# Attention beside a mixture of experts on eight cores: stacked queries and keys made on TensorE, heads as 32-partition tiles, and another order of expert units

## The edit

The trip through memory is gone. TensorE multiplies the rotated queries and keys by 0/1 matrices, which puts head h of a group on partitions 32h to 32h + 23 (three parts of eight rows), with the maxima in row 24; ScalarE copies the result out of PSUM. A head's products then run over 24 or 25 rows of its own 32-partition tile, two heads at a time, into two banks. VectorE reduces both heads in one instruction and negates. The turned maxima go through the bank of the maximum products. The values share the bank of the turns. Eight expert units (16 halves) stand ahead of the pause of the experts, four of them ahead of the first attention step; the down products follow their unit by seven units, not three. The third load of experts has a buffer of its own and no wait, and stands with the load of the down weights ahead of that of Wo. The routing of the first tile is mixed with the first expert halves; it finds the best four with match_replace instead of comparisons and an index. Token rows are read and written two adjacent ones for each partition. The warm-up products in the loop are gone.

```diff
-BACK = 8
-PVLAG = 2
-FIRST_HALVES = {-3: 0, -2: 1, -1: 2, 2: 3}
-PAUSE = 6
-QM_SLOTS = 2 * GROUPS
+LAG = 9
+PV_STEP = LAG + 4
+FIRST = -8
+PAUSE_AT, PAUSE = 8, 8
 WIDE_SLOTS = 2
-WARM_ROUTING = 12, 7
-WARM_STEPS = {4: 6, 8: 6}
 WARM = 7
-ROUTE_PARTS = 10
-ROUTE_GATE = 7
-ROUTING = 19
-ROUTE_STEP = 6
+ROUTE_PARTS = 8
+ROUTING = 16
+ROUTE_STEP = 16
+TAKEN = -3.0e38
+NEVER = 3.0e38
 SPLIT_LEAD = 3
-CHUNK_WAIT = 1
-Y_WAIT = 7
-CHAIN = 6
+CHAIN = 8
+WEIGHT_LAG = 6
+DOWN_LAG = 7
+Y_WAIT = 5
+W_STEPS = (0, 35)
+SELECT_STEP = 2
...
+def selections():
+    out = np.zeros((TILE, 2, 2, P), np.float32)
+    for n, rounded in enumerate(((0, 1), (0, 2))):
+        for part in range(PARTS):
+            for h in range(GH):
+                for d in range(HD):
+                    out[h * HD + d, n, 0 if part in rounded else 1, h * TILE + part * HD + d] = 1.0
+    return np.tile(out.reshape(TILE, 4 * P), (GROUPS, 1))
...
     def half(s):
-        return s - PAUSE + len(FIRST_HALVES) if s >= PAUSE else FIRST_HALVES.get(s, NONE)
+        if s < PAUSE_AT:
+            return s - FIRST
+        return s - FIRST - PAUSE if s >= PAUSE_AT + PAUSE else NONE
     def turns_at(s):
         q, uses = half(s), []
         uses += [("w", i) for i in range(NT) if W_STEPS[i] == s]
...
+        if 0 <= s - SELECT_STEP < 2 * GROUPS:
+            uses.append(("select", s - SELECT_STEP))
+        c, r = divmod(s - PV_STEP, 8)
+        if r == 5 and 0 <= c < AU // 2:
             uses.append(("out", c))
-        c, r = divmod(s - (8 + BACK + PVLAG) - 3, 8)
-        if c % 2 == 1 and r == 0 and 0 <= c < AU // 2:
+        if r == 6 and c % 2 == 1 and 0 <= c < AU // 2:
             uses.append(("back", c // 2))
-        c, r = divmod(s - (8 + BACK + PVLAG) - 4, 8)
-        if c % 2 == 1 and r == 0 and 0 <= c < AU // 2:
+        if r == 7 and c % 2 == 1 and 0 <= c < AU // 2:
             uses.append(("wo", c // 2))
...
+        GB, UB = ps("gate_bank"), ps("up_bank")
+        MXP, SCP = ps("max_banks", 2 * T), ps("score_banks", 2 * T)
+        YB, MB = ps("y_bank"), ps("misc_bank")
+        XB, VB = (GB, UB), (YB, MB, GB)
+        QKB = (MXP[:, 0:T], MXP[:, T:2 * T], SCP[:, 0:T], SCP[:, T:2 * T])
...
             load_experts(0)
             sp.dma_start(rbias[:, :], router_b.rearrange("(a c) -> a c", a=1).broadcast_to([P, E])).then_inc(small_in, 16)
             load_experts(1)
+            sp.dma_start(wd[:, :, :], moe_w[:, 2, :, :]).then_inc(wd_in, 16)
+            load_experts(2)
             sp.dma_start(woT[:, :], wo_w).then_inc(small_in, 16)
...
+            def misc_free(use):
+                wait(pe, misc_used, misc[use])
+                before = sum(step_of["out", c] < step_of[use] for c in range(AU // 2))
+                if use[0] == "out":
+                    pe.wait_ge(ot_done, use[1] + 1)
+                else:
+                    wait(pe, ot_done, before)
...
+            def select_group(n, g, out, stop_only):
+                r = head_rows(g, TILE)
+                if not stop_only:
+                    return pe.matmul(out, sel[r, n, 0, :], qk1[r, n, :], start=True, stop=False)
+                return pe.matmul(out, sel[r, n, 1, :], qk2[r, n, :], start=False, stop=True)
+            def select_first(n):
+                if n == 0:
+                    pe.wait_ge(sel_ready, 1)
+                pe.wait_ge(qk1_done, n + 1)
+                for f, banks in enumerate((MXP, SCP)):
+                    if n:
+                        pe.wait_ge(sel_used, f + 1)
+                    else:
+                        pe.wait_ge(rope_done, 2 * (f + 1))
+                    for second in range(2):
+                        if second and f == 0:
+                            pe.wait_ge(qk2_done, n + 1)
+                        for e in range(2):
+                            last = select_group(n, 2 * f + e, banks[:, e * T:(e + 1) * T], second)
+                    last.then_inc(sel_done, 1)
+            def select_late(k):
+                n, g = divmod(k, GROUPS)
+                pe.wait_ge(qk2_done, 2 + n + 1)
+                select_group(n, g, MB[:, :], 0)
+                return select_group(n, g, MB[:, :], 1)
+            def maxima(a):
+                u, hp = divmod(a, 2)
                 b, g = divmod(u, GROUPS)
...
+                i, j = divmod(b, NB)
+                if hp == 0:
+                    if i:
+                        pe.wait_ge(misc_used, misc["select", GROUPS + g] + 1)
+                    else:
+                        pe.wait_ge(sel_used, 4)
+                if a == 0:
                     pe.wait_ge(late_done, 4)
-                wait(pe, mx_used, s if s >= BACK else s - 3)
+                wait(pe, mx_used, a)
+                if hp == 0:
+                    wait(pe, mt_used, u)
                 for q in range(QB):
-                    last = pe.matmul(bank_of_max(s)[:, q * L:(q + 1) * L], QM[0:STACK, u % QM_SLOTS, h, q * P:(q + 1) * P],
-                                     KS[b][0:STACK, g, :], start=True, stop=True)
+                    for e in range(2):
+                        r = head_rows(2 * hp + e, STACK)
+                        last = pe.matmul(MXP[:, e * T + q * L:e * T + (q + 1) * L], QS[r, i, g, j * L + q * P:j * L + (q + 1) * P],
+                                         KS[r, i, g, j * L:(j + 1) * L], start=True, stop=True)
                 last.then_inc(mx_done, 1)
-            def scores(k):
-                u, kb, hp = k // 4, (k // 2) % 2, k % 2
+            def scores(a):
+                u, hp = divmod(a, 2)
                 b, g = divmod(u, GROUPS)
-                if k % 4 == 0:
+                i, j = divmod(b, NB)
+                if hp == 0:
                     pe.wait_ge(m_in[u % 2], 16 * (u // 2 + 1))
...
+                wait(pe, p_done, a)
+                for kb in range(QB):
+                    for e in range(2):
+                        r = head_rows(2 * hp + e, ROWS)
+                        last = pe.matmul(SCP[:, e * T + kb * L:e * T + (kb + 1) * L], KS[r, i, g, j * L + kb * P:j * L + (kb + 1) * P],
+                                         QS[r, i, g, j * L:(j + 1) * L], start=True, stop=True)
+                last.then_inc(s_done, 1)
+            def values(u):
                 b, g = divmod(u, GROUPS)
-                if k == 0:
+                if u == 0:
                     pe.wait_ge(v_ready, 3)
                     pe.wait_ge(v_ones, 1)
...
+                if u % 2 == 0:
+                    before = sum(step_of[use] < PV_STEP + 4 * u for use in misc)
+                    wait(pe, misc_used, before)
+                pe.wait_ge(p_done, 2 * u + 2)
+                for kb in range(QB):
+                    for j in range(GH):
+                        last = pe.matmul(MB[TILE * j:TILE * j + TILE, (g % 2) * L:(g % 2 + 1) * L], V[:, b * QB + kb, GH * g + j, :],
+                                         PT[:, (2 * u + j // 2) % 4, (j % 2) * T + kb * L:(j % 2) * T + (kb + 1) * L],
+                                         start=(kb == 0), stop=(kb == QB - 1))
                 last.then_inc(pv_done, 1)
             def turn_max(u):
-                pe.wait_ge(mx_used, 4 * (u + 1))
-                return pe.transpose(MB[0:GH * QB, 0:P], MX[:, u % 2].rearrange("p h q -> p (h q)"), ident)
+                pe.wait_ge(mx_used, 2 * (u + 1))
+                pe.transpose(MXP[0:GH * QB, 0:P], MX[:, u % 2].rearrange("p h q -> p (h q)"), ident).then_inc(mt_done, 1)
...
             project(0, 0)
             project(0, 1)
             values_in()
-            project(1, 0)
-            project(1, 1)
+            select_first(0)
             for s in STEPS:
                 q = half(s)
...
+                if s % 4 == 3 and 0 <= s // 4 < AU:
+                    turn_max(s // 4)
                 if 0 <= q < 2 * MU:
                     (up if q % 2 else gate)(q // 2)
+                if q == 0:
+                    select_first(1)
                 if q in (1, 2):
...
+                    project(1, q - 1)
+                if s % 2 == 0 and 0 <= s // 2 < AP:
+                    maxima(s // 2)
+                a, r = divmod(s - LAG, 2)
+                if r == 0 and 0 <= a < AP:
+                    scores(a)
                 for use in turns_at(s):
                     turn(use, TURNS[use[0]])
                 m = q // 2 - DOWN_LAG
                 if q % 2 == 0 and 0 <= m < MU:
                     down(m)
...
+                u, r = divmod(s - PV_STEP, 4)
+                if r == 0 and 0 <= u < AU:
+                    values(u)
...
+            def keep_selected(n, f):
+                act.wait_ge(sel_done, 2 * n + f + 1)
+                place = (KS, QS)[n][:, 0, 2 * f:2 * f + 2, :].rearrange("p g t -> p (g t)")
+                src = (MXP, SCP)[f][:, :]
+                if n:
+                    act.activation(place, src, ACT.Copy).then_inc(sel_used, 1)
+                else:
+                    act.activation(place, src, ACT.Identity, bias=tab[:, C_ONE:C_ONE + 1]).then_inc(sel_used, 1)
...
```

(135 more changed lines are left out.)

217 lines of the change are left out of this document (72 added, 145 removed).

## The program it belongs to

```python
xn = layernorm(x)                                  # x: (32, 256, 128)
q, k, v = (xn @ W.T + b for each of Wq, Wk, Wv)    # 16 heads of 8
q, k = rope(q), rope(k)
attn = softmax(q @ k.T / sqrt(8)) @ v
scores = sigmoid(xn @ router_weight.T)             # 32 experts, 4 groups
# the best 2 groups by the sum of their 2 highest (scores + bias), then the best 4 experts in them
w = scores[best4] / sum(scores[best4]) * 2.5
mixed = sum over best4 of w * (down_e @ (silu(gate_e @ xn) * (up_e @ xn)))
shared = shared_down @ (silu(shared_gate @ xn) * (shared_up @ xn))
y = x + attn @ Wo.T + bo + mixed + shared
```

## The kernel as it stood

| | |
|---|---|
| time, median of 3 (lowest to highest) | 207.31 us (206.24 to 208.89) |
| the profiled execution's own time | 207.28 us |
| its span on the core shown, the slowest | 205.7 us |
| busy: TensorE / VectorE / ScalarE / GpSimd | 169.3 / 134.8 / 82.9 / 71.1 us |
| granted TensorE clock, 40 to 60 us / 100 to 180 us | 0.66 / 1.00 |
| DMA share of time, 0 to 20 us / 20 to 40 us | 0.67 / 0.47 |
| TensorE idle before its first maximum product, for a load of queries | 10.8 us |

### Its profile

The page is one execution under the profiler, slowest core; times in us unless marked ns, Lnnn a source line. Parts: engine busy times, 40 slices in busy tenths (PEclk is TensorE's granted clock), DMA queues, the critical chain, the costliest instruction groups (busy, mean ns, idle before and its releaser), DMA issues.

```text
span 205.7 us, 3749 instructions; the slowest of 8 cores (201.4 to 205.7 us)
## 1 busy us (share of the span) xinstructions
PE 169.3 (82%) x940; PEld 112.6 (55%) x940; DVE 134.8 (66%) x324; ACT 82.9 (40%) x167; POOL 71.1 (35%) x62
## 2 busy tenths in 40 slices
PE   0069982601969999987899999999999999999993
PEld 0056972501856656653576565656657666665522
DVE  3458999500697988894976667667676677654512
ACT  0056570301023554624455554373344445436440
POOL 8232571352033453142574322132224322332200
PEclk9999998755696999999999999999999999999999
DMA  4866932422595328694254032123133031230001
GB/s 94 246 171 242 273 79 95 151 88 73 132 204 122 105 102 270 184 190 112 69 116 103 13 104 67 39 77 107 55 100 100 6 102 43 65 104 1 0 0 54
DMA packets 13924, 21.88 MB, mean 106 GB/s; under 512 B 1584, under 2 KB 6960, under 8 KB 13680
## 3 DMA queue, kind: packets, MB, share of 16 engines
q1 hardware_dynamic: 12832, 20.96, 37.6%
q10 hardware_dynamic: 1072, 0.69, 1.5%
HBM read 16.19 MB, written 3.80 MB: 97 GB/s over the span
## 4 chain that ended last, share of the span: by engine, by line
PE 62%; DMA 22%; SPq 5%; DVE 4%; issue 3%; ACT 1%; POOL 1%; ACTq 0%; DVEq 0%; POOLq 0%
PE bank L606 13%; PE bank L517 9%; DMA spill<-qk 8%; PE bank L546 8%; PE bank L448 7%; PE bank L449 7%; PE bank L530 7%; PE bank L450 6%; DMA woT<-wo_w 6%; DMA stage<-moe_w 6%; SPq L337 2%; PE bank L558 2%; DMA QM<-spill 2%; SPq L331 1%; DVE PT L870 1%
## 5 line engine op out<-in xcount | busy, mean ns | idle before, releaser
L817 POOL TENSOR_TENSOR chain<-chain,WB 128x512 f32<-128x512 f32 x31 | 39.7, 1283 | 73.4 <-DVE chain L1000 59.9
L964 DVE TENSOR_REDUCE MX<-bank 128x2 f32<-128x512 f32 x64 | 43.9, 689 | 25.0 <-PE bank L517 24.5
L517 PE MATMUL bank<-KS,QM 96*128 96x256 f32 x128 | 41.1, 406 | 14.4 <-DMA QM<-spill 10.8
L711 ACT ACTIVATE PT<-bank 128x512 f32<-128x512 f32 x64 | 38.0, 594 | 29.0 <-PE bank L530 29.0
L517 PEld LDWEIGHTS bank<-KS,QM 96*128 96x128 f32 x128 | 22.5, 198 | 40.6 <-issue 40.3
L994 DVE SCALAR_TENSOR_TENSOR chain<-chain,bank 128x512 f32<-128x512 f32 x34 | 23.3, 684 | 23.3 <-ACT chain L725 23.1
L606 PE MATMUL bank<-chain,wd 128*128 128x512 f32 x68 | 35.6, 605 | 0.0
L725 ACT ACTIVATE chain<-bank 128x512 f32<-128x512 f32 x34 | 20.3, 596 | 35.3 <-PE bank L450 35.3
L448 PE MATMUL bank<-xs,wm 128*128 128x512 f32 x68 | 29.2, 430 | 4.3 <-DVE chain L994 3.6
L449 PE MATMUL bank<-xs,wm 128*128 128x512 f32 x68 | 27.5, 405 | 0.0
L450 PE MATMUL bank<-xs,wm 128*128 128x512 f32 x68 | 27.3, 402 | 0.0
(11 more groups left out here) (104 smaller groups left out, 167.5 us busy)
## 6 DMA issues: line engine op xcount, KB each, us to landing
WB<-wide SPq DMA_DIRECT2D x32, 256.0 KB, 4.1
spill<-qk SPq DMA_DIRECT2D x12, 256.0 KB
stage<-moe_w SPq DMA_DIRECT2D x2, 768.0 KB, 13.6
QM<-QM SPq DMA_DIRECT2D x1, 1536.0 KB, 9.4
KS<-spill SPq DMA_DIRECT2D x4, 384.0 KB, 11.1
QM<-spill SPq DMA_DIRECT2D x16, 96.0 KB
wd<-moe_w SPq DMA_DIRECT2D x1, 1088.0 KB, 14.6
WB<-moe_w SPq DMA_DIRECT2D x1, 640.0 KB, 11.3
```

Source lines behind the costliest of these rows:

```text
L517: last = pe.matmul(bank_of_max(s)[:, q * L:(q + 1) * L], QM[0:STACK, u % QM_SLOTS, h, q * P:(q + 1) * P], KS[b][0:STACK, g, :], start=True ...
L711: act.activation(PT[:, k % 4, :], SB[k % 2][:, :], ACT.Exp, scale=1.0 / float(np.sqrt(np.float32(HD)))).then_inc(p_done, 1)
L817: pool.tensor_tensor(chain[:, m % CHAIN, :], chain[:, m % CHAIN, :], WB[:, w % WIDE_SLOTS, r % 2, :], ALU.mult).then_inc(c_done, 1)
L964: v.tensor_reduce(MX[:, u % 2, h, :], bank_of_max(s)[:, :].rearrange("p (q c) -> p q c", q=QB), AX.X, ALU.max).then_inc(mx_used, 1)
```

## Timing with the edit

The kernel now needs 13.2% more time.

| | before | after |
|---|---|---|
| time, median (lowest to highest) | 207.05 us (206.24 to 208.89) | 234.65 us (233.48 to 236.12) |
| ratio to before, 95% interval | | 1.132 (1.125 to 1.139) |
| span on the core shown | 205.7 us | 233.5 us |
| busy: TensorE / VectorE / GpSimd | 169.3 / 134.8 / 71.1 us | 189.3 / 127.1 / 68.3 us |

A forecast was written before the change was run, and what follows sets the result against it. Bounds: the spill and an expert-load stall early, TensorE's own work from about 100 us. 207 - 6 - 3 - 12 - 3 - 16 + 11 + 4 = 182 us; predicted 183 us, range 172 to 198 us.

The forecast's parts named there:

- First maxima at 45 us, 6 us earlier: Start of the kernel: without the trip through memory, maxima start near 45 us, despite a Wo load 7 to 8 us later.
- Four more expert halves by then, worth 3 us: Before the first maxima: four more expert halves are already done when they start, a gain of 3 us.
- Warm-ups gone, 3 us: On TensorE: most of the warm-up transposes are removed, a gain of about 3 us.
- The stall on the expert load, 12 us: At 83.7 us: the second load of expert weights holds everything for 11.83 us; removing this stall gains about 12 us.
- Pairs of heads overlap, 16 us: Steady part: heads in different 32-row groups overlap, so maxima and scores fall 0.5 us per two steps, 16 us in all.
- The turn of the maxima, 11 us: Turn one step after its unit's second reduction, through the same bank: a charge of 0.7 us in each of 16 units.
- Late selections, 4 us: TensorE selections that come late: a cost of 4 us more.
- The other side: Row pairs run one after the other, scores cost 8 us more, Wo lands later: about 212 us; slower by over 2% 0.04.

## Afterwards

### Why the prediction was wrong

The forecast was 183 us, 24 us faster, and the kernel took 234.65 us, 27.6 us slower. The main cause: what the change removed was worth only about 6 us (3.9 us at the start and 2.4 us for a load of expert weights), and two things of the new order that no term of the forecast held cost more than twice that. With the products of the heads and the selections over 24 to 32 rows TensorE ran at 1.2 GHz from 52 to 88 us (with the same products over all 128 rows the kernel took 226.27 us, 8.4 us less), and the second tile's routing stood in VectorE's queue ahead of the gate products (moved into the experts' pause, the kernel took 227.27 us, 7.4 us less). The pairs of heads, the hoped-for gain, gave nothing net.

- **First maxima at 45 us, 6 us earlier: nearly right.** They came at 46.4 us, 3.9 us earlier than the 50.3 us before on the slowest cores and 2.0 us by the medians of the eight, with the Wo load 3.6 us later and not the 7 to 8 us that were charged.
- **Four more expert halves by then, worth 3 us: not kept.** At the first maximum product the changed kernel had done nine halves, the one before three. At step 16 it was 17 and 14, for the experts pause in steps 8 to 16, and TensorE waited there for 5.4 of 17.5 us: 2.96 us for the reductions ahead of two turns of the maxima, 1.49 us for ScalarE's copies of the selections and 0.95 us for an exponential. In the kernel before it was busy for 17.1 of the 17.2 us of these steps, and did eight halves.
- **Warm-ups gone, 3 us: wrong.** The kernel before without them took 207.86 us beside 207.71 us. The time they took on TensorE was not on the path.
- **The stall on the expert load, 12 us: mis-sized.** The chain of waits has 11.83 us on that load, and the forecast took it for idle time of TensorE. TensorE was busy for 13.8 of the 16 us around it, with attention. Given a buffer of its own and an early issue, in the kernel before, that load made it 2.4 us faster, with an interval that just takes in nothing.
- **Pairs of heads overlap, 16 us: the mechanism was right, the price wrong, the largest error among the terms.** With one head of each pair left out the kernel took 235.55 us, no less than with both, so the second head costs nothing. But four products of 256 columns took 0.43 us, in two waves of 0.215 us, where the same products over whole rows took 0.46 us. Each pass in front of the small tiles took 0.32 us and not 0.23 us, and the first one behind them 0.31 to 0.34 us. The Trainium skill (TensorEngine Tiling (Array Packing), Key Properties) says that a change of tiling mode drains TensorE; these rows agree, at about 0.1 us each way. In steps 40 to 56 the heads' products and the expert passes around them, each counted to the start of the next, took 23.2 us together, against 23.0 us before. Four steps took 9.3 us, against 8.5 us before, and 9.3 us with whole rows as well. The Trainium skill (TensorE: Matmul & The Clock Gate, Why this matters for your kernels) has a single product of 32 rows at the time of one of 128, and only tiles side by side as a gain. The run with one head bears out the second; on the first the rows differ, and they decide: two products in one 32-row tile took 0.43 us here, and four over whole rows 0.46 us.
- **The turn of the maxima, 11 us: right in kind, too large.** TensorE did lose 0.69 us (1.55 us for 0.86 us of work), but in the steady part only in every other unit, since the others have a turn of the outputs there. Issued one expert half later, it let the kernel take 231.57 us, 3.1 us less; the waits in the experts' pause stayed.
- **Late selections, 4 us: right at the full clock.** With whole rows a late one took 0.47 us, eight of them 3.8 us. In the changed kernel, at 1.2 GHz, one took 1.15 us, up to 9 us in all; the difference is part of what the clock cost.
- **Not in the forecast: the clock.** From 46 to 78 us the granted clock was 0.62 and 0.50 in two stretches of 16 us, and 1.00 and 0.89 with whole rows, at no more busy time. Steps 0 to 16 took 39.8 us and 30.8 us. With 66 warm-up products the clock was 1.00 to 78 us too, but the kernel took 239.05 us: the clock was bought with work on the path. Whether the clock followed the few rows or the changes between row tiles and the whole array stays open.
- **Not in the forecast: the queue of VectorE.** It was busy for 54% of the span. In steps 16 to 30 a reduction of 1.23 us, 0.6 to 3.4 us of routing and then the gate product followed each other in one step, and the gate bank stayed taken. Steps 16 to 32 fell from 45.8 to 38.9 us when the routing moved. Its operations were long beside multiplications of GpSimd: two that took 1.56 us there took 0.41 us in the pause, and seven such make some 6.7 us, an estimate. That this is a wait for GpSimd fits the rows and was not run alone. The granted clock was 0.89 from 100 to 116 us before the move and 1.00 after it, which is in the 7.4 us too.
- **The other side:** slower through pairs that ran one after the other, 212 us. The kernel was slower for other reasons.

Open: the three that were measured alone, 8.4, 7.4 and 3.1 us, make 18.9 us, if the first adds to the others, which was not run. The rest of the 27.6 us and of the 6 us gained was not taken apart by runs. In steps 40 to 56 the changed kernel took 37.3 us and the one before 34.0 us. There the down products, from the start of each to the next start and so with the waits of the turns in them, took 7.3 us against 3.7 us. Some 4 us stand after step 62, where the changed kernel has done 63 expert halves and 24 down products, and the one before 60 and 27.

### What to carry to other kernels

The length of a load on the chain of waits is not what its removal gives: look at what the bottleneck engine did in that window first. Before counting on small tiles, price a group of them with its entry and exit from the trace, and look at the granted clock as well: the same products over few rows may be fast enough and still go with a lower clock. An engine at 54% can set the pace in a stretch: look for the short operations that stand in its queue between a release and the buffer that the bottleneck waits for, and for another engine's work beside them that makes them long.

### What was not expected of the hardware

- The granted clock did not follow the busy time: it was 0.50 from 62 to 78 us at 12.8 of 16 us busy with 24 to 32-row products among the whole ones, 0.89 at 11.0 us busy with whole rows.
- Of two heads in different row tiles the second was free: 235.55 us with half of the products, 234.65 us with all; two and four products both took 0.43 us.
- A pass of 0.23 us took 0.31 to 0.34 us when a 32-row or 32-column group stood before or behind it.
- Two small operations of VectorE took 1.56 us beside a multiplication on GpSimd, and 0.41 us where GpSimd was idle.
